# The experts' second layer as three f16 products, its input split on three engines, in a fused token-mixing, state-space and expert kernel

### Which function is being tuned?

```python
def _L0_ffn_ref(z, norm_w, w_macro, w_micro, w1, w2):      # z is 8 x 384 x 256
    for _ in range(LOOPS):                                 # 2
        zn = _rmsnorm(z, norm_w)
        x = zn.reshape(T, D)
        combine = _combine_weights(x, w_macro, w_micro)    # T x 8
        h = jax.nn.silu(jnp.einsum('td,efd->tef', x, w1))  # 8 experts, 256 -> 512
        y = jnp.einsum('tef,edf->ted', h, w2)              # 512 -> 256
        mixed = jnp.einsum('ted,te->td', y, combine)
        z = z + mixed.reshape(B, S, D)
    return z

def step(h, inp):                                          # the state-space block, one token
    u, d, b, c = inp
    dA = jnp.exp(d[..., None] * A)                         # 512 channels x 16 states
    h = h * dA + (d * u)[..., None] * b[:, None, :]
    y = jnp.einsum('bds,bs->bd', h, c)
    return (h, y)
```

### What does the change do?

It does five things.

1. The second layer's weights W2 are staged twice like those of the first (`w2_load`, `w2_max`, `w2_top`, `w2_scale`, `w2_again`, `w2_split`, `w2_low`), scaled by a power of two and split into two f16 halves.
2. The SiLU output goes to a float32 buffer HF. For each half of an expert (two of four blocks, 128x768) ScalarE writes a scaled f16 copy (`hi`), VectorE scales HF in place (`h_scale`), and GpSimd subtracts the two to get the f16 rest (`low_h`). The second layer then takes three f16 products for each float32 product. The scale is undone in the weights of `weigh`, whose arithmetic is rewritten with fewer instructions.
3. For the first item the 16 states and the skip term are summed by TensorE into four PSUM banks, by products with the identity (`y_add`), in place of the accumulating DMAs.
4. For the first item the token mixer and the projections use all free PSUM banks in turn (`FREE`), and the mask and its exponential come as stages of their own after the first loads.
5. Two buffers hold decays, in place of three (DAS), and the lists of all engines are new.

```diff
-DAS = 3
+DAS = 2
-        W2 = sb("W2", [P, E, FB, D])
+        W2 = sb("W2", [P, 2, E, FB, D], F16)
-        HH = sb("HH", [P, 2, FB, T])
+        HF = sb("HF", [P, FB, T])
+        HH = sb("HH", [P, 2, 2, FB, T], F16)
+        FREE = [MP[:, 3, :], HP[:, 0, :], HP[:, 1, :], YP[:, 0, :], YP[:, 1, :], MP[:, 2, :]]
+        HALF_SUM = [HP[:, :, 0:T], YP[:, :, 0:T]]
+        Y_SUM = [HP[:, 0, 0:T], HP[:, 1, 0:T], YP[:, 0, 0:T], YP[:, 1, 0:T]]
+        def pj(i, r):
+            return FREE[r if i == 0 else 0]
...
                 elif stage == "project":
                     r, = k
-                    if r:
+                    if i and r:
                         pe.wait_ge(kv_made, 4 * i + r)
...
+                elif stage == "y_add":
+                    n, = k
+                    if n:
+                        pe.wait_ge(hc_made, n)
+                    else:
+                        pe.wait_ge(weights_in, ALL_LATER)
+                        pe.wait_ge(y_started, M)
+                    for m in range(M):
+                        mm = matmul(Y_SUM[m], IDENT[:, :], ST[:, (n - 1) % RING, m, :] if n else Y[:, m, :], n, S)
+                    mm.then_inc(y_in_psum, 1)
...
                     if c == 0:
-                        pe.wait_ge(w2_in, 16)
-                    pe.wait_ge(silued, FB * (NX * i + n + 1))
+                        pe.wait_ge(w2_lowed, E)
+                    pe.wait_ge(low_made, 2 * (NX * i + n + 1))
...
                     for fb in range(FB):
-                        mm = matmul(y_out(c), HH[:, n % 2, fb, tb * P:(tb + 1) * P], W2[:, n % E, fb, :], fb, FB)
+                        for t, (a, b) in enumerate(((0, 0), (0, 1), (1, 0))):
+                            mm = matmul(y_out(c), HH[:, n % 2, a, fb, tb * P:(tb + 1) * P], W2[:, b, n % E, fb, :],
+                                        3 * fb + t, 3 * FB)
                     mm.then_inc(y_done, 1)
...
-                    if fb == 0 and NX * i + n >= 2:
+                    if fb % 2 == 0 and NX * i + n:
+                        act.wait_ge(low_made, 2 * (NX * i + n - 1) + fb // 2 + 1)
+                    a.activation(HF[:, fb, :], HP[:, fb % 2, 0:T], ACT.Silu, scale=UNSCALE[:, 0:1]).then_inc(silued, 1)
+                elif stage == "hi":
+                    n, half = k
+                    own = slice(2 * half, 2 * half + 2)
+                    act.wait_ge(silued, FB * (NX * i + n) + 2 * half + 2)
+                    if i == 0 and n == 0:
+                        act.wait_ge(w2_lowed, E)
+                    if half == 0 and NX * i + n >= 2:
                         act.wait_ge(y_done, TB * (NX * i + n - 1))
-                    a.activation(HH[:, n % 2, fb, :], HP[:, fb % 2, 0:T], ACT.Silu, scale=UNSCALE[:, 0:1]).then_inc(silued, 1)
+                    a.activation(HH[:, n % 2, 0, own, :], HF[:, own, :], ACT.Copy, scale=HSCALE[:, 0:1]).then_inc(hi_made, 1)
...
+                elif stage == "w2_split":
+                    e, = k
+                    n = STAGED["w2_again"] + e
+                    act.wait_ge(w2_scaled, 1)
+                    act.wait_ge(staged[n % 3], 16 * (n // 3 + 1))
+                    slot = STAGE[:, n % 3]
+                    a.activation(slot, slot, ACT.Copy, scale=W2SCALE[:, 0:1]).then_inc(w2_timed, 1)
+                    act.wait_ge(w2_timed, e + 1)
+                    a.activation(W2[:, 0, e].rearrange("p f d -> p (f d)"), slot, ACT.Copy).then_inc(w2_high, 1)
...
+                elif stage == "h_scale":
+                    n, half = k
+                    own = slice(2 * half, 2 * half + 2)
+                    dve.wait_ge(hi_made, 2 * (NX * i + n) + half + 1)
+                    v.tensor_scalar(HF[:, own, :], HF[:, own, :], HSCALE[:, 0:1], None, ALU.mult).then_inc(h_scaled, 1)
...
                     if s:
-                        pool.wait_ge(y_summed, 16 * n)
+                        pool.wait_ge(y_summed, 16 * ((S - 1) * (i - 1) + s))
...
+                elif stage == "low_h":
+                    n, half = k
+                    own = slice(2 * half, 2 * half + 2)
+                    pool.wait_ge(h_scaled, 2 * (NX * i + n) + half + 1)
+                    g.tensor_tensor(HH[:, n % 2, 1, own, :], HF[:, own, :], HH[:, n % 2, 0, own, :], ALU.subtract)\
+                        .then_inc(low_made, 1)
...
+                elif stage == "w2_low":
+                    e, = k
+                    pool.wait_ge(w2_high, e + 1)
+                    g.tensor_tensor(W2[:, 1, e].rearrange("p f d -> p (f d)"), STAGE[:, (STAGED["w2_again"] + e) % 3],
+                                    W2[:, 0, e].rearrange("p f d -> p (f d)"), ALU.subtract).then_inc(w2_lowed, 1)
```

More of the change, by code:

```diff
@@ L102 @@
[L102 to L121, removed]
@@ L122 @@
-        conv.1++ conv.2++ out_stats.0+ out_stats.1+ add.12.2 add.13.0 out_stats.2+ out_norm+ conv.3++ zn.0.0+
-        zn.0.1+ zn.0.2+ z+ add.13.1 add.13.2 low.0+ bc++ xb.0++ add.14.0 xb.1++ xb.2++ add.14.1 xb.3++ add.14.2
-        add.15.0 ope++ add.15.1 add.15.2 del++ shift.0+ weigh.0+ add.0.0+ add.0.1+ add.0.2+ add.1.0+ db.0.0++
-        scan.0.0++ db.0.1++ scan.0.1++
+        mask tok_kv.0 w1_max.0 tok_kv.1 tok_kv.2 tok_kv.3 w1_max.1 tok_y.0 tok_y.1 w1_max.2 w1_max.3 tok_stats
+        tok_norm w1_max.4 tok_x2 w1_max.5 w1_max.6 conv.0 conv.1 conv.2 conv.3 w2_max.0 w1_max.7 bc xb.0 w1_top
@@ new lines @@
+        pick xb.1 w2_max.1 xb.2 xb.3 w2_max.2 ope w2_max.3 del w2_max.4 db.0.0 w1_scale w2_max.5 scan.0.0
+        w2_max.6 db.0.1 scan.0.1 w2_max.7 w2_top db.1.0 scan.1.0 db.1.1 scan.1.1 tok_kv.0+ db.2.0 scan.2.0
+        db.2.1 tok_kv.1+ scan.2.1 db.3.0 w2_scale scan.3.0 tok_kv.2+ db.3.1 scan.3.1 db.4.0 scan.4.0 db.4.1
+        scan.4.1 tok_kv.3+ db.5.0 scan.5.0 db.5.1 scan.5.1 db.6.0 scan.6.0 db.6.1 tok_y.0+ scan.6.1 db.7.0
+        scan.7.0 db.7.1 scan.7.1 db.8.0 tok_y.1+ scan.8.0 db.8.1 scan.8.1 db.9.0 scan.9.0 db.9.1 scan.9.1
@@ new lines @@
+        db.10.0 tok_stats+ tok_norm+ scan.10.0 db.10.1 tok_x2+ scan.10.1 db.11.0 scan.11.0 db.11.1 scan.11.1
+        db.12.0 scan.12.0 db.12.1 scan.12.1 db.13.0 scan.13.0 db.13.1 scan.13.1 db.14.0 scan.14.0 db.14.1
+        scan.14.1 db.15.0 scan.15.0 db.15.1 scan.15.1 finish.0 finish.1 conv.0+ conv.1+ conv.2+ out_stats.0
+        conv.3+ out_stats.1 out_stats.2 bc+ xb.0+ out_norm xb.1+ zn.0.0 zn.0.1 zn.0.2 xb.2+ xb.3+ ope+ low.0
+        del+ shift.0 db.0.0+ scan.0.0+ db.0.1+ z scan.0.1+ weigh.0 h_scale.0.0 db.1.0+ h_scale.0.1 scan.1.0+
@@ L126 @@
+        db.1.1+ scan.1.1+ db.2.0+ add.0.0 h_scale.1.0 scan.2.0+ db.2.1+ scan.2.1+ h_scale.1.1 add.0.1 db.3.0+
+        h_scale.2.0 add.0.2 h_scale.2.1 scan.3.0+ add.1.0 tok_kv.0++ add.1.1 add.1.2 db.3.1+ h_scale.3.0
+        scan.3.1+ add.2.0 h_scale.3.1 db.4.0+ add.2.1 add.2.2 h_scale.4.0 add.3.0 scan.4.0+ db.4.1+ add.3.1
+        h_scale.4.1 add.3.2 scan.4.1+
     """,
     "POOL": """
-        pow1 pow2 beta w1_scale w1_low.0 w1_low.1 w1_low.2 w1_low.3 w1_low.4 w1_low.5 c_times.0 sum.0 c_times.1
@@ L134 @@
-        sum.11+ c_times.12+ sum.12+ c_times.13+ sum.13+ c_times.14+ sum.14+ pow3+ pow4+ c_times.0++
+        pow1 pow2 w1_scale c_times.0 w1_low.0 w2_scale w1_low.1 c_times.1 c_times.2 w1_low.2 w1_low.3 c_times.3
+        w1_low.4 c_times.4 w1_low.5 c_times.5 w1_low.6 c_times.6 w1_low.7 w2_low.0 w2_low.1 c_times.7 c_times.8
+        w2_low.2 w2_low.3 pow1+ pow2+ beta c_times.9 c_times.10 c_times.11 w2_low.4 w2_low.5 c_times.12
+        c_times.13 w2_low.6 c_times.14 pow3 beta+ pow4 w2_low.7 low_h.0.0 low_h.0.1 c_times.0+ sum.0+ c_times.1+
@@ L135 @@
+        low_h.1.0 sum.1+ low_h.1.1 c_times.2+ low_h.2.0 sum.2+ low_h.2.1 low_h.3.0 low_h.3.1 low_h.4.0
+        c_times.3+ low_h.4.1 sum.3+
     """,
@@ L183 @@
[L183 to L186 removed]
+        tok_kv.1 h_scale.5.0-- db.5.0- tok_kv.2 scan.5.0- add.4.0-- db.5.1- scan.5.1- h_scale.5.1-- add.4.1--
@@ new lines @@
+        db.6.0- scan.6.0- add.4.2-- db.6.1- add.5.0-- h_scale.6.0-- scan.6.1- db.7.0- tok_kv.3 add.5.1--
+        add.5.2-- scan.7.0- h_scale.6.1-- tok_y.0 db.7.1- h_scale.7.0-- scan.7.1- db.8.0- h_scale.7.1--
+        add.6.0-- scan.8.0- tok_y.1 add.6.1-- db.8.1- add.6.2-- scan.8.1- add.7.0-- db.9.0- scan.9.0- db.9.1-
+        scan.9.1- add.7.1-- db.10.0- add.7.2-- scan.10.0- db.10.1- zn.1.0-- zn.1.1-- zn.1.2-- scan.10.1- low.1--
+        tok_stats db.11.0- tok_norm h_scale.8.0-- scan.11.0- h_scale.8.1-- db.11.1- scan.11.1- tok_x2
@@ new lines @@
+        h_scale.9.0-- h_scale.9.1-- shift.1-- db.12.0- weigh.1-- add.8.0-- add.8.1-- add.8.2-- scan.12.0-
+        add.9.0-- h_scale.10.0-- h_scale.10.1-- db.12.1- scan.12.1- db.13.0- add.9.1-- scan.13.0- db.13.1-
+        h_scale.11.0-- scan.13.1- add.9.2-- db.14.0- h_scale.11.1-- scan.14.0- add.10.0-- add.10.1-- db.14.1-
+        h_scale.12.0-- scan.14.1- add.10.2-- h_scale.12.1-- add.11.0-- db.15.0- add.11.1-- scan.15.0- db.15.1-
+        add.11.2-- scan.15.1- conv.0 h_scale.13.0-- h_scale.13.1-- conv.1 finish.0- finish.1- add.12.0--
@@ new lines @@
```

(121 more changed lines are left out.)

278 lines of the change are left out of this document (128 added, 150 removed).

### What does the profiler show before the change?

The page is one execution under the profiler, slowest core; times in us unless marked ns, Lnnn a source line. Parts: engine busy times, 40 slices in busy tenths (PEclk is TensorE's granted clock), DMA queues, the critical chain, the costliest instruction groups (busy, mean ns, idle before and its releaser), DMA issues. The chain is left out here.

```text
span 1774.6 us, 22039 instructions
## 1 busy us (share of the span) xinstructions
PE 1558.6 (88%) x7792; PEld 1110.3 (63%) x7792; DVE 1342.1 (76%) x2090; ACT 1084.5 (61%) x1673; POOL 612.7 (35%) x357
## 2 busy tenths in 40 slices
PE   4544279999999999999998999999999999889989
PEld 2212047766776667666776667666776677667767
DVE  3588868898689978998789878998789878773121
ACT  1493239873896559763996479754987387633232
POOL 0356503552155404551255305540355215430000
PEclk8665579999999999999999999999999999999999
DMA  8236502642154504551254405550354316440000
GB/s 303 85 75 133 124 15 56 132 98 63 32 123 88 107 20 94 116 107 33 54 121 90 85 20 112 118 109 20 68 115 90 63 33 131 97 89 10 1 1 10
DMA packets 45706, 143.70 MB, mean 81 GB/s; under 512 B 5642, under 2 KB 26636, under 8 KB 45340
## 3 DMA queue, kind: packets, MB, share of 16 engines
q0 software_dynamic: 17280, 94.38, 26.7%
q1 hardware_dynamic: 28316, 47.91, 9.2%
HBM read 44.36 MB, written 3.54 MB: 27 GB/s over the span
## 5 line engine op out<-in xcount | busy, mean ns | idle before, releaser
L416 PE MATMUL YP<-W,HH 128*128 128x256 f32 x3072 | 715.2, 380 | 0.0
L416 PEld LDWEIGHTS YP<-W,HH 128*128 128x128 f32 x3072 | 574.8, 190 | 98.1 <-issue 10.1
L1025 POOL TENSOR_TENSOR ST<-ST,CB 128x1536 f32<-128x1536 f32 x120 | 415.9, 3466 | 588.7 <-DVE ST L854 583.6
L416 PE MATMUL HP<-ZNT,W 128*128 128x384 f16 x3072 | 551.8, 331 | 19.9 <-DVE ZNT L908 15.4
L854 DVE TENSOR_TENSOR_SCAN ST<-DA,MP 128x768 f32<-128x768 f32 x256 | 448.5, 1752 | 24.6 <-DMA U<-ST 3.8
L676 ACT ACTIVATE HH<-HP,UNSCALE 128x384 f32<-128x384 f32 x512 | 285.4, 578 | 288.4 <-PE HP L416 286.4
L416 PEld LDWEIGHTS HP<-ZNT,W 128*128 128x128 f16 x3072 | 301.2, 99 | 240.0 <-DVE ZNT L908 19.4
L658 ACT ACTIVATE DA<-DEL,CHAN 128x383 f32<-128x383 f32 x512 | 270.4, 602 | 55.8 <-DVE ST L854 54.9
L972 DVE SCALAR_TENSOR_TENSOR Z<-YP,COMB,Z 128x256 f32<-128x256 f32 x384 | 167.2, 476 | 142.1 <-PE YP L416 139.4
L844 DVE TENSOR_TENSOR MP<-DU,MP 128x768 f32<-128x768 f32 x256 | 245.4, 959 | 22.9 <-PE MP L416 7.7
L676 ACT ACT_TABLE_LOAD x128 | 164.2, 1283 | 11.8 <-PE YP L416 9.6
(11 more groups left out here) (154 smaller groups left out, 1186.9 us busy)
## 6 DMA issues: line engine op xcount, KB each, us to landing
U<-ST POOLq DMA_DIRECT2D x120, 768.0 KB, 6.4
CB<-rows_c SPq DMA_DIRECT2D x128, 192.0 KB, 3.2
HH<-in_w SPq DMA_DIRECT2D x16, 512.0 KB, 4.2
W<-in_w SPq DMA_DIRECT2D x1, 4096.0 KB, 17.5
out_h<-Z SPq DMA_DIRECT2D x8, 384.0 KB, 2.5
X<-in_x SPq DMA_DIRECT2D x8, 256.0 KB, 3.5
WIN<-in_w_in SPq DMA_DIRECT2D x1, 1024.0 KB
H<-in_txt SPq DMA_DIRECT2D x8, 128.0 KB, 2.2
```

Source lines behind the costliest of these rows:

```text
L416: return nc.tensor.matmul(out_, lhsT, rhs, start=(k == 0), stop=(k == n - 1))
L1025: g.tensor_tensor(ST[:, s % RING], ST[:, s % RING], CB[:, n % CBS, :].unsqueeze(1).to_broadcast([P, M, T]), ALU.mult).then_inc(hc_made, 1)
```

### What were the times without the change?

| | |
|---|---|
| time, median of 3 runs | 1779.06 us (1773.75 to 1779.28) |
| the profiled execution: time, span | 1776.71 us, 1774.6 us |
| mean granted TensorE clock | 0.938 of full |
| TensorE busy, weight loads | 1558.6 us (88%), 1110.3 us (63%) |
| VectorE busy | 1342.1 us (76%) |
| ScalarE busy | 1084.5 us (61%) |
| GpSimd busy | 612.7 us (35%) |

### Did it help?

Slower: a run takes 2.8% more time than it did.

The changed kernel takes 1826.93 us (median of 4 runs, 1825.22 to 1833.92) against 1778.64 us before; the ratio is 1.0283 (95% interval 1.0262 to 1.0304). It is slower by 48 us.

What follows compares the result with a forecast made beforehand. TensorE bounds the steady part before, VectorE after, TensorE alone the end. From 1779 us it took off 25 (steady items), 30 (end) and 30 (beginning), about 1694; it predicted 1692 us, 1620 to 1755.

Steps and rivals of the forecast that it cites:

- TensorE drops by 17 to 20 us an item: Second layer, 48 tiles an item: f16 products of 256 columns replace float32, 1.38 us a tile for 1.73; TensorE to some 166.
- VectorE rises from 164 to 183 us an item: Steady items: 32 half-split scalings at 0.6 us each raise VectorE from about 164 to 183 us an item.
- So VectorE becomes the limit and an item takes 188 us: Steady part: VectorE replaces TensorE as the limit; an item takes about 188 us in place of about 192.
- Six items were to give back 25 us: Steady part: six items at about 188 us in place of about 192 give back about 25 us.
- The forecast's other side: Steady items: scaling 0.9 us or more, slowed by GpSimd, VectorE's item about 197, queues waiting; about 1800 us; slower 0.10.
- The lists are neutral: Whole kernel: the prediction does not state this; its sum has no term for the new lists.
- The beginning gives 30 us: First item: sums leave the DMA queue, scans run faster, spare PSUM banks remove waits; about 30 us net of weight splitting.
- The end gives 30 us: After the scans: TensorE alone sets the pace, an expert 8.0 us for 9.1; some 28 experts give about 30 us.
- its 28 experts: End of the kernel: the number of experts over which the saving from 9.1 to 8.0 us each was counted.
- ScalarE's item: Steady part: ScalarE, with copies of about 0.8 us added, stays below the limit at about 163 us an item.
- 768 elements at the scan's pace: VectorE's scaling in each half-split: about 0.9 us at the scan's kind of pace, against 0.48; 0.6 taken.

### Why was the prediction wrong?

The forecast was 1692 us, faster; the kernel takes 1827 us against 1779 us, slower. Below, "the middle" is the stretch of seven items between the first and the last item's output product of the state-space block: 1357 us before, 1433 us after.

**The main cause, as measured.** The work that the split puts on the other engines costs more than the shorter products give back. With the float32 layer left in the rest of the changed kernel it took 1818 us; with three f16 products and no split 1712 us, so the products give back 106 us; with the split 1827 us, so the split takes 115 us. The rest of the change (the new order of all lists, two decay buffers, the new beginning) takes 39 us with the float32 layer in place, 1818 against 1779 us. The sum is 39 - 106 + 115 = +48 us. What the f16 products would give in the old lists was not run.

**It is the engines' work far more than the hand-offs between them.** With copy, scaling and subtraction shrunk to two elements a row, and every wait and buffer of the changed kernel kept, the kernel took 1711.5 us, as without any split. Shrunk one at a time, the scaling on VectorE gave 50 us, the subtraction on GpSimd 46 us, the copy on ScalarE 14 us, together 110 of the 115 us. The steps last 0.6, 1.7 and 0.9 us, so the gain doesn't follow the length of the chain that they form. The scaling alone at its places in the list, with no one waiting for it, took the kernel from 1712 to 1819 us; that is more than its share in the changed kernel, for without the waits it took 0.99 us in the mean in place of 0.69, and one SiLU buffer was given up for it. How much the full length of the chain adds to the work was not separated.

VectorE's added work goes with added time. Against the kernel without a split, VectorE's busy time in the middle rose by 155 us in the changed kernel, 164 with the copy shrunk, 112 with the subtraction shrunk, 188 with the scaling alone and 359 with scaling and subtraction alone, and the middle grew by 110, 96, 65, 105 and 257 us, 0.56 to 0.72 us for each us of VectorE. This is no fixed price: with the scaling shrunk it was 57 us of time for 54 us of work, with GpSimd's and ScalarE's work still in place, and with all three shrunk 15 us of work cost nothing.

**GpSimd's part reaches VectorE.** When the subtraction was shrunk, VectorE's busy time fell by 44 us with its own instructions unchanged, and the middle by 45 us. ScalarE's wait for the subtraction fell as well, from 68 to 14 us, and TensorE's from 27.7 to 7.1 us; which of these carried the gain was not separated. In the changed kernel's timeline (start, duration) two collisions stand side by side:

```profile
1611.41 1.64 POOL L1155 TENSOR_TENSOR HH<-HF,HH 128x768 f16<-128x768 f32 x1 [0.50 <-DVE HF L999]
...
1611.81 1.26 DVE L991 TENSOR_TENSOR LG<-LG,MX 128x12 f32<-128x12 f32 x1
...
1613.01 3.46 POOL L1116 TENSOR_TENSOR ST<-ST,CB 128x1536 f32<-128x1536 f32 x1
1613.10 0.95 DVE L908 TENSOR_TENSOR MP<-DU,MP 128x768 f32<-128x768 f32 x1
...
1613.96 2.58 DVE L1012 TENSOR_TENSOR RK<-PR 128x48 f32<-128x48 f32 x1
```

A subtraction of 12 elements a row, which takes 0.17 us at the shortest in this trace, lasts 1.26 us and ends at 1613.07 with GpSimd's subtraction (1613.05); a product of 48 elements, 0.21 us at the median, lasts 2.58 us and ends at 1616.54 with GpSimd's product (1616.47). Not every VectorE instruction is held up: the product of 768 elements between them, which reads one input from PSUM (MP), took its usual 0.95 us inside the same GpSimd product. The Trainium skill, page "SBUF — State Buffer", section "SBUF: two separate sides", says that VectorE and GpSimd share a pair of ports as an exclusive lock, held for a whole instruction; VectorE takes part with instructions that run in a two-port mode, or that read two SBUF inputs (then only against a GpSimd instruction that reads SBUF). The trace agrees with that: the ends coincide within 0.1 us in both pairs.

**Step by step.**

- *TensorE drops by 17 to 20 us an item, a tile from 1.73 to 1.38 us or less.* Right: a tile takes 1.31 us. Against the kernel before, TensorE's busy time in the middle fell by 92 us in 7 items, 13 us an item, with the granted clock down from 0.99 to 0.95; in the same lists, the float32 layer against three products without a split, it fell from 1311 to 1177 us, 19 us an item.
- *VectorE rises from 164 to 183 us an item, a scaling taking 0.6 us.* Close: 1288 / 7 = 184 us, a scaling 0.61 us at the median and 0.69 us in the mean.
- *So VectorE becomes the limit and an item takes 188 us.* This step failed. It let VectorE be busy for 97% of the item, with TensorE at 166 of 188 us, 88%: together 185%. An item takes 1433 / 7 = 204.7 us, with VectorE busy 90% of it and TensorE 84%. Even without any split, where VectorE had 162 us of work an item and TensorE 168, an item took 189 us, with the two engines at 86 and 89% of it. In the middle of the ten kernels measured with the new lists the two shares add up to 172 to 178% (179% before, with the old lists); VectorE came to 94% once, and TensorE was at 80% then. That the fixed order of the lists sets this ceiling is an inference. Six items were to give back 25 us; the middle's seven took 76 us more. The forecast's other side named 197 us an item for a scaling of 0.9 us that GpSimd slows further. It had the sign of that case and the slowing (0.61 to 0.69 us) right, but the scaling was not that long, and the waits on the three engines by themselves cost nothing.
- *The lists are neutral.* Not said, but assumed, and wrong: the same float32 work took 39 us more in them.
- *The beginning gives 30 us.* This failed too: it gave 2.4. The scans of the first item begin at 86.3 us in place of 103.1, but they end at 221.4 us in place of 215.6: the two timelines' first and 32nd scans stand below, before and then after.

```profile
103.09 1.75 DVE L854 TENSOR_TENSOR_SCAN ST<-DA,MP 128x768 f32<-128x768 f32 x1 [0.55 <-ACT DA L658]
...
213.87 1.75 DVE L854 TENSOR_TENSOR_SCAN ST<-DA,MP 128x768 f32<-128x768 f32 x1
```

```profile
86.31 1.74 DVE L921 TENSOR_TENSOR_SCAN ST<-DA,MP 128x768 f32<-128x768 f32 x1
...
219.65 1.75 DVE L921 TENSOR_TENSOR_SCAN ST<-DA,MP 128x768 f32<-128x768 f32 x1
```

The first item's sums did leave the DMA queue, and the scans still spread over 135 us in place of 113. VectorE's work between them is nearly the same (102 against 99 us); it is idle for 33 us in place of 13. Of these 20 us, 12 are one stop, which the timeline of all engines follows back:

```profile
115.00 3.41 POOL L1116 TENSOR_TENSOR ST<-ST,CB 128x1536 f32<-128x1536 f32 x1
...
118.46 2.93 PE L442 MATMUL HP<-ST,IDENT 128*128 128x384 f32 x4 [11.22 <-POOL ST L1116]
...
124.76 0.28 ACT L626 ACTIVATE EK<-MP 128x128 f32<-128x128 f32 x1 [12.89 <-PE MP L442]
...
125.23 0.29 DVE L796 TENSOR_TENSOR EK<-EK,MP 128x128 f32<-128x128 f32 x1 [12.04 <-ACT SG L628]
```

VectorE's list has a product of the next item's token mixer there. It waits for ScalarE, and ScalarE for a projection on TensorE. TensorE's list has a part of the new sum ahead of that projection, and that waits 11.2 us for GpSimd's product with C. So the sum that was taken from the DMA queue held up VectorE by way of TensorE. What makes up the other 8 us was not separated.

- *The end gives 30 us.* It gave 21.5: right in kind. An expert takes 7.8 us in place of 9.1 (two rounds of 1.95 us and three tiles), as the forecast had it with 8.0; its 28 experts are too many. The end of the kernel before holds 440 records of the second layer at 24 an expert, about 18 experts:

```profile
L416 PE MATMUL YP<-W,HH 128*128 128x256 f32 x440 | 100.6, 380 | 0.0
```

Two smaller figures of the forecast don't follow from what it names. ScalarE's item comes to about 160 us (280 of 400 us, at 192 us an item, and 32 copies of 0.81 us), not 163; it measured 151. And 768 elements at the scan's pace would be 1.75 us, not 0.9. Neither changed its sum.

What stays open is how much of the 39 us is the order of the lists alone. A third decay buffer in the new lists gave nothing with the f16 products and no split (1716 against 1712 us); with the float32 layer it was not tried.

### What carries over to other kernels?

When work moves from the busiest engine to others, don't price the new period by the next busiest engine at nearly full: see how far the lists let the leading pair come together (here the shares of VectorE and TensorE added up to 172 to 178%, where the forecast needed 185%). Work put on the second engine costs time even while that engine is below its limit: here 0.56 to 0.72 us for each microsecond in five of the kernels, though not in all. Work for GpSimd is not free for VectorE: look in the trace for short VectorE instructions that end together with a GpSimd one. And price a new order of the lists as a change by itself, by running the old work in it.

### What did the runs show of the hardware that was not expected?

- A VectorE scaling of 128x768 float32 takes 0.61 us at the median, but 3.64 us when it starts just after a GpSimd product of 3.43 us; its mean rose from 0.69 us in the changed kernel, where GpSimd waits for it, to 0.99 us at the same places with neither the waits nor the subtractions, and to 1.37 us when GpSimd's subtractions ran without waits too.
- A VectorE product of 768 elements with one input in PSUM took its usual 0.95 us inside a GpSimd product of 3.46 us, while one of 48 elements behind it, on SBUF alone, lasted 2.58 us in place of 0.21 and ended with GpSimd's.
- A VectorE scaling of two elements a row still took 0.25 us in the mean (0.17 us where GpSimd's and ScalarE's part were small too), and a full one of 768 elements 0.61 us at the median.
